# Four of eight 1 MB loads of the row-wise keys issued by GpSimd instead of SyncE

## The edit

SyncE's program loses the issues of row blocks 4 to 7, which stood between the transposing transfers (`turn_exp`) and the loads of adj of the first tile, with their waits for both low halves. GpSimd's program gains them: block g + 3 is issued right after GpSimd's part of the low half of block g, for g = 1 to 4, with the wait for VectorE's part. The last block waits, as before, for all column blocks. ScalarE waits for these blocks on three semaphores of their own; to pay for them, three other semaphores are merged into ones that the same engine raises later or earlier.

```diff
@@ SyncE
                 if g == 0:
                     sp.wait_ge(c_ready, 1)
-                elif g in (3, G - 1):
-                    keys_split(sp, NXT if g == 3 else G)
-                elif g > 3:
-                    rows_split(sp, g - 2)
+                elif g == 3:
+                    keys_split(sp, NXT)
                 sp.dma_start(xn_stage[g], x_n_blocks[g].rearrange("p (j d) -> p j d", j=JB)
                              ).then_inc(xn_in[g % KC], 16)
...
                             turn_exp(n * G + g + NP - 1)
-                        if n == 0 and g < KC:
-                            load_x(KC + g)
                         if (n, g) == (0, 4):
                             load_small()
@@ GpSimd
                 ins.then_inc(xn_lo_shared, 1)
+                if 1 <= g <= KC:
+
+                    if g < KC:
+                        rows_split(pool, g + 1)
+                    else:
+                        keys_split(pool, G)
+                    pool.dma_start(xn_stage[g + 3], x_n_blocks[g + 3].rearrange("p (j d) -> p j d", j=JB)
+                                   ).then_inc(xn_pool_in[(g - 1) % 3], 16)
                 if g == 3:
                     gather_rows("head", PICKS)
@@ ScalarE
             def xn_high(g):
-                act.wait_ge(xn_in[g % KC], 16 * (g // KC + 1))
+                if g < KC:
+                    act.wait_ge(xn_in[g], 16)
+                else:
+                    act.wait_ge(xn_pool_in[(g - KC) % 3], 16 * ((g - KC) // 3 + 1))
```

More of the change, by code:

```diff
@@ L174, in adj_resnorm_kernel @@
         g_out = rows[:, 1, 4 * D:4 * D + OWN * D].rearrange("p (t d) -> p t d", d=D)
-        const_set, small_in, bq_in, bq_hi, bias_set = sems("const_set small_in bq_in bq_hi bias_set")
+        const_set, small_in, bq_in = sems("const_set small_in bq_in")
         wqk_in = [[sem(f"wq_in{o}"), sem(f"wk_in{o}")] for o in range(KC)]
@@ L182, in adj_resnorm_kernel @@
         xn_in = [sem(f"xn_in{k}") for k in range(KC)]
+        xn_pool_in = [sem(f"xn_pool_in{k}") for k in range(3)]
         xt_hi, xt_lo, xt_scaled, xt_lo_shared, xn_hi, xn_lo, xn_lo_shared = sems(
@@ L200, in adj_resnorm_kernel @@
         early_in = [sem("early_in0"), sem("early_in1")]
-        last_set, last_turned, last_hi, last_lo, last_half, half_chain = sems(
-            "last_set last_turned last_hi last_lo last_half half_chain")
+        last_set, last_turned, last_hi, last_lo, half_chain = sems(
+            "last_set last_turned last_hi last_lo half_chain")
         cand_set, place_set, scan_chain, idx_set = sems("cand_set place_set scan_chain idx_set")
@@ L720, in small @@
                         split_product(psum, lambda a, c: lastT[:, a, c, :], lambda b, c: wv[:, b, c, cols],
-                                      None if half else last_lo).then_inc(j_done if half else last_half, 1)
+                                      None if half else last_lo).then_inc(j_done if half else last_turned, 1)
                 elif step == ("Jf", LAST - 1):
@@ L790, in _ @@
                         mm.then_inc(m_ready, 1)
-            pe.wait_ge(bias_set, 1)
+            pe.wait_ge(w_lo, 2 * KC + 1)
             for jc in range(KC):
@@ L989, in _ @@
             act.wait_ge(bq_in, 16)
-            scaled(bq16[:, :, 0], bqc[:, :], B_UP).then_inc(bq_hi, 1)
+            scaled(bq16[:, :, 0], bqc[:, :], B_UP).then_inc(w_hi, 1)
             for n in range(NY):
@@ L1163, in small @@
                         else:
-                            dve.wait_ge(last_half, 1)
+                            dve.wait_ge(last_turned, KC + 1)
                         dve.scalar_tensor_tensor(out=rows_at[:, cols], in0=psum, scalar=1.0 / (ROW_UP * W_UP),
@@ L1311, in _ @@
                     lo_part(w16[:, w, 1, o, :], wf[:, w, o, :], W_UP, w16[:, w, 0, o, :]).then_inc(w_lo, 1)
-            dve.wait_ge(bq_hi, 1)
-            lo_part(bq16[:, :, 1], bqc[:, :], B_UP, bq16[:, :, 0]).then_inc(bias_set, 1)
+            dve.wait_ge(w_hi, 2 * KC + 1)
+            lo_part(bq16[:, :, 1], bqc[:, :], B_UP, bq16[:, :, 0]).then_inc(w_lo, 1)
             for n in range(NY):
```

## The program it belongs to

```python
def _L0_gnn_ref(x, spatial_encoding, edge_encoding, Wq, bq, Wk, bk, Wv, bv):
    q = x @ Wq.T + bq
    k = x @ Wk.T + bk
    v = x @ Wv.T + bv
    a = q @ k.T / sqrt(512) + spatial_encoding + edge_encoding
    return softmax(a, axis=-1) @ v
# layer 0: x is (4096, 512), adj (4096, 4096) serves as both encodings
x = layernorm(x + _L0_gnn_ref(x, adj, adj, Wq, bq, Wk, bk, Wv, bv))
# layer 1: graph attention over adj with 8 heads, then the same residual and norm
x = layernorm(x + _L1_gnn_ref(x, adj, W, b, a_self, a_neigh))
```

## The kernel as it stood

| | before |
|---|---|
| time, median of 3 runs | 441.61 us (441.18 to 465.35) |
| time of the profiled execution | 440.97 us |
| its span, slowest core (7) | 439.2 us |
| spans of the eight cores | 434.2 to 439.2 us |
| PE busy | 411.3 us, 94% |
| DVE, ACT, POOL busy | 231.6, 159.6, 96.5 us |
| queue of SyncE (q1) | 54.81 MB, 50.7% of 16 DMA engines |
| queue of GpSimd (q0) | 10.49 MB, 9.7% |

### Profiler output for the unedited kernel

One profiled execution on the slowest core, in us unless ns is written; L12 is line 12 of the kernel. 1 busy time (PEld: TensorE's weight loads), 2 busy tenths in 40 slices (PEclk: granted clock), 3 DMA queues, 4 the chain that ended last, 5 costly groups with the idle time before them and its releaser, 6 DMA issues.

```text
span 439.2 us, 5600 instructions; the slowest of 8 cores (434.2 to 439.2 us)
## 1 busy us (share of the span) xinstructions
PE 411.3 (94%) x1968; PEld 192.4 (44%) x1968; DVE 231.6 (53%) x518; ACT 159.6 (36%) x308; POOL 96.5 (22%) x103
## 2 busy tenths in 40 slices
PE   4999996987999999999999999999999999999990
PEld 1544442432443444444444444444444444444450
DVE  3699999668577546433433243443433333545322
ACT  4665548454622341214231233553141212436010
POOL 0002443542361105030412220031301020101110
PEclk9999998998999999999999999999999999999996
DMA  7999953999798688645553454535264434346401
GB/s 202 315 313 336 332 201 60 240 330 243 141 173 159 166 205 194 129 97 144 102 138 77 128 123 81 132 91 113 48 149 101 112 71 105 83 79 121 96 3 52
DMA packets 84643, 65.72 MB, mean 150 GB/s; under 512 B 70016, under 2 KB 70016, under 8 KB 82432
## 3 DMA queue, kind: packets, MB, share of 16 engines
q1 hardware_dynamic: 81408, 54.81, 50.7%
q0 software_dynamic: 3200, 10.49, 9.7%
HBM read 45.36 MB, written 3.15 MB: 110 GB/s over the span
## 4 chain that ended last, share of the span: by engine, by line
PE 71%; DVE 15%; issue 5%; DMA 3%; ACT 1%; POOL 1%; SPq 1%; another core or an unknown queue 0%; DVEq 0%; POOLq 0%; ACTq 0%
PE O L702 32%; PE T L679 12%; PE S L679 11%; PE B L679 10%; DVE cidx L1067 3%; DVE rows L1100 3%; DMA rows<-adj_own 2%; DVE cand L1062 2%; PE A L741 2%; PE S L787 1%; DVE p_rows L1120 1%; DVE x_cols L1041 1%; DVE x_rows L1114 1%; PE T L805 1%; PE A L787 1%
## 5 line engine op out<-in xcount | busy, mean ns | idle before, releaser
L702 PE MATMUL O<-x_rows,spare 128*128 128x512 f16 x516 | 119.4, 382 | 5.4 <-DMA spare<-p_rows 5.4
L679 PE MATMUL S<-x_cols,y 128*128 128x512 f16 x384 | 87.6, 379 | 0.6 <-DVE y L1343 0.5
L679 PE MATMUL T<-x_cols,y 128*128 128x512 f16 x384 | 87.4, 379 | 0.0
L702 PEld LDWEIGHTS O<-x_rows,spare 128*128 128x128 f16 x516 | 50.7, 99 | 64.4 <-DMA spare<-p_rows 6.4
L1120 DVE TENSOR_TENSOR p_rows<-rows,p_rows 128x512 f16<-128x512 f32 x64 | 45.4, 710 | 25.4 <-ACT p_rows L865 25.0
L702 PE MATMUL O<-x_rows,p_third 128*128 128x512 f16 x252 | 57.8, 379 | 0.0
L679 PEld LDWEIGHTS S<-x_cols,y 128*128 128x128 f16 x384 | 37.4, 98 | 46.3 <-issue 0.9
L679 PEld LDWEIGHTS T<-x_cols,y 128*128 128x128 f16 x384 | 37.6, 98 | 45.3
L1100 DVE CUSTOM_DVE_ANT_0 rows<-T,rows 128x512 f32<-128x512 f32 x32 | 22.0, 688 | 59.0 <-issue 39.0
L609 POOL DMA_INDIRECT rows<-adj,pick x32 | 31.9, 998 | 69.2 <-DVE p_rows L1120 64.9
L891 ACT ACTIVATE rows<-rows,nbias 128x512 f32<-128x512 f32 x64 | 45.6, 713 | 4.0 <-DVE nbias L1108 4.0
(11 more groups left out here) (154 smaller groups left out, 340.0 us busy)
## 6 DMA issues: line engine op xcount, KB each, us to landing
rows<-adj_own SPq DMA_DIRECT2D x32, 256.0 KB, 10.9
x_rows<-x_n_blocks SPq DMA_DIRECT2D x7, 1024.0 KB, 10.6
x_rows<-x_t_blocks SPq DMA_DIRECT2D x4, 1024.0 KB, 21.6
spare<-x_t_blocks SPq DMA_DIRECT2D x2, 1024.0 KB, 16.7
wv<-x_t_blocks SPq DMA_DIRECT2D x2, 1024.0 KB, 18.2
spare<-adj_own SPq DMA_DIRECT2D x8, 256.0 KB, 4.2
x_rows<-wq SPq DMA_DIRECT2D x4, 256.0 KB, 6.1
x_rows<-wk SPq DMA_DIRECT2D x4, 256.0 KB, 6.3
```

Source lines behind the costliest of these rows:

```text
L679: mm = pe.matmul(psum, sta(a, k), mov(b, k), start=(k + a + b == 0), stop=(k == KC - 1 and a == 1))
L702: mm = pe.matmul(O[n % 2][:, :], pT[k % NP][:, a, j, :], xn[:, g * JB + j, b, :], start=(g + j + a + b == 0), stop=(g == G - 1 and j == JB ...
```

## A guess before measuring

TensorE was taken to bound the kernel (411.3 of 439.2 us). Idle time of 4.8 us and clock of 1.7 us made 6.5 us, about 4 us counted on, giving 437.5 us, range 434 to 442 us.

## Timing with the edit

The kernel now needs 3.3% more time.

The kernel became slower: 455.06 us against 441.67 us (medians of 4 runs each), 13.4 us more; the ratio is 1.0327, 3.27% more, with a 95% interval from 1.0242 to 1.0412. Medians here are over all runs of a kernel, ratios leave out the disturbed runs that take some per cent longer whatever the kernel, and where the two differ, the ratio is what counts. All eight cores take part in the metric, and they differ now: 437.4 to 458.5 us in the profiled execution, which is the slowest of the four, against 434.2 to 439.2 us before.

What follows compares the result with a forecast made beforehand.

Steps and rivals of the forecast that it cites:

- TensorE bounds, and what happens in the first tile reaches the end: Whole kernel: TensorE busy 411.3 of 439.2 us, hardly waiting after the first tile, so first-tile gains or losses reach the end.
- Adj blocks and transposes no longer stand behind the large loads once these leave SyncE's queue: First tile, SyncE's queue: moving four large loads out frees adj blocks, one landing only after 10.65 us, and transposes.
- GpSimd has room, and issues earlier: First tile: GpSimd idle 5.21 us ahead of block 3, done there at 87.25 us; SyncE issues block 6 at 90.51 us.
- About 4 of 6.5 us of idle time and clock can be won: TensorE, 85 to 110 us: idle 4.8 us plus clock 1.7 us can be won, about 4 us counted on.
- the clock's part: TensorE's reduced clock behind its idle time in the first tile: 0.14 x 5 + 0.20 x 5 = 1.7 us to win.
- If slower, then by an issue of 4 us or by bandwidth that the loads take from the transposes, near 446 us: First tile: ScalarE's copies and weights come late by some 4 us once; chance 0.04 for slower by over 2%.

## Afterwards

### Why the prediction was wrong

The main cause: once the row blocks (loads of 1 MB) come through a second queue, they are in flight together with the transposing transfers of the weights on SyncE's queue, and the two hold each other up. On core 3 of the changed kernel a transpose took 29.8 us to land, where the slowest of the kernel before took 8.6 us on this core, two row blocks took 23.0 us in the median instead of 7.5 to 9.0 us, and the 16 DMA engines moved 53 GB/s from 85 to 95 us while busy; TensorE waited 20.0 us for two transposes. With the first eight transposes replaced by plain copies of as many bytes, and everything else of the change kept, the kernel took 443.97 us, 1.0039 times the kernel before, instead of 1.0327 times; the kernel before with the same copies came out at 0.998 times.

The steps, one by one:

- *TensorE bounds, and what happens in the first tile reaches the end.* Right. On core 3 of the profiled execution TensorE waited 18.2 us longer between 75 and 135 us, and the span grew by 20.7 us. (This execution is the slowest of the four; the medians are 13.4 us apart.)
- *Adj blocks and transposes no longer stand behind the large loads once these leave SyncE's queue.* This is the step that failed. They left the queue, but not the DMA engines: an adj block (256 KB) issued at 87 us landed 29.4 us later, where 10.65 us had been the wait that I meant to remove. On SyncE's queue the loads had been in line with the transposes, and the two were in each other's way much less: transposes issued from 75 to 105 us landed there in 4.1 to 8.6 us, against 3.1 to 3.2 us where waits kept them apart from row blocks and up to 29.8 us in the changed kernel. A wait behind a large transfer in a queue was read as a cost only.
- *GpSimd has room, and issues earlier.* Right: 0.56 to 0.74 us an issue, the last at 91.4 instead of 95.4 us on core 3. It gained nothing, since the three blocks behind the first then took 20.7 to 25.3 us to land.
- *About 4 of 6.5 us of idle time and clock can be won.* Wrong in sign: the median rose by 13.4 us. The 6.5 us were also a little too many: 2.85 us of standing still are counted again in the clock's part, and over the time in which TensorE was busy the same rows give 0.14 x 2.15 + 0.20 x 5 = 1.3 us in place of 1.7 us.
- *If slower, then by an issue of 4 us or by bandwidth that the loads take from the transposes, near 446 us.* The first did not happen, as an issue took 0.74 us at most. The second named the right pair of transfers, but as a sharing of bandwidth, a few microseconds once. Sharing alone is what the run with plain copies shows, 0.4% above the kernel before and 0.6% above the kernel before with such copies; the rest needs the transposes.

Two other readings fell. It is not GpSimd's software queue: with the blocks on ScalarE's hardware queue the kernel took 465.15 us, a transpose held SyncE for 21.26 us, 1.0539 times the kernel before. And it is not that the transposes are dear as such: kept apart from the row blocks by waits, each issued in 1.22 us and landed in 3.1 to 3.2 us on the slowest core. That kernel still took 457.09 us, 1.0232 times the kernel before: TensorE waited 16.3 us there for a gather and for subtractions that stood behind the held issues in GpSimd's program, so keeping the two apart by waits gave the transfers back their speed and not the kernel its time. With the loads back on SyncE and only the three merged semaphores kept, the ratio was 1.0055 with an interval from 0.9993 to 1.0116, so these explain a small part of the 3.27% at most. Queue and time of issue changed together (the first moved block at 75.7 instead of 78.4 us on core 3); no run moved the time alone, so its share is not shown.

The Trainium skill, page "DMA: Bandwidth & Descriptors", section "Issuing engines are not separate DMA queues", says that transfers started by different engines run on the same 16 DMA engines and interleave, so that using several issuers saves issue time alone. The trace agrees in that the second queue brought no further engine time (a DMA share of 1.09 against 1.15 from 85 to 95 us, same core). By that rule the move would be worth at most the issue time; here, beside transposes, it cost 13.4 us, and the measurement decides.

What stays open is what inside the DMA engines holds the two. The records show it at single packets: on the slowest core the 8 KB packets of the row blocks on GpSimd's queue take 0.32 us at the median and up to 8.1 us in the changed kernel, at most 1.4 us where they were kept apart from the transposes (2.5 us on any core), and at most 1.4 us with plain copies in place of the transposes. They do not say which packet waited for which. The Trainium skill, page "DMA: Bandwidth & Descriptors", section "Queues, rings and completion order", says that each engine takes turns between its queues packet by packet; no run here shows the grain of it.

### What to carry to other kernels

A transposing transfer should not share its time with large copies from another queue: here one queue for both was the faster order, and plain copies in place of the transposes took the loss away. Look at GB/s against the DMA share, since engines that are busy at 53 GB/s are held, not loaded. A wait behind a big transfer in the same queue can be the cheaper order. Before moving a transfer, ask which transfers it will then be in flight with, not only which it stood in front of.

### What the runs showed that I had not expected

- Busy DMA engines can be nearly idle in bytes: shares of 1.09 and 1.39 at 53 and 84 GB/s, with the same transfers that reach 323 GB/s at 1.15 from one queue.
- The hold-up reaches the issuing engine: a transpose that issues in 1.22 us took up to 17.1 us of SyncE's queue in the changed kernel and 21.26 us beside ScalarE's queue, so the adj loads behind it were not even started. A plain copy of as many bytes took 0.60 us to issue at the median, in either kernel, and 2.5 us at most.
- The cores are hit differently, with the same program. In the profiled execution core 6 had 437.4 us and core 3 458.5 us; in another, core 3 had 436.6 us and core 2 453.1 us. That it depends on how the transfers happen to meet is argued from this, not shown.
